# A transformer block on eight cores: the common order of steps of all engines is written anew

**Trace summary.** How to read it: one execution, slowest core, us unless ns; L and a number is a source line. 1 busy time by engine, 2 the same in 40 slices (tenths; PEclk the granted TensorE clock), 3 DMA queues, 4 the chain that set the end, 5 groups by cost and what they waited for, 6 DMA issues and landing times.

```text
span 191.7 us, 4646 instructions; the slowest of 8 cores (187.5 to 191.7 us)
## 1 busy us (share of the span) xinstructions
PE 170.0 (89%) x1857; PEld 107.5 (56%) x1857; DVE 152.7 (80%) x291; ACT 113.5 (59%) x182; POOL 92.0 (48%) x119
## 2 busy tenths in 40 slices
PE   8764699798998699999999989999999999998980
PEld 5551355443444354445646544566887887886860
DVE  7699999799989477797388999764868897986753
ACT  3230016668796535968784896998745755855400
POOL 6069526280050600037479278891571970953611
PEclk9997579999999957999999999999999999999998
DMA  5632305216200200520200200000000000000020
GB/s 128 153 99 56 110 1 134 65 56 140 57 5 0 87 0 0 142 55 3 84 3 0 89 2 4 1 3 0 3 0 0 5 0 3 0 0 2 18 68 27
DMA packets 12080, 7.69 MB, mean 40 GB/s; under 512 B 1929, under 2 KB 11914, under 8 KB 12058
## 3 DMA queue, kind: packets, MB, share of 16 engines
q1 hardware_dynamic: 11770, 7.06, 13.6%
q10 hardware_dynamic: 288, 0.33, 0.8%
HBM read 3.65 MB, written 0.52 MB: 22 GB/s over the span
## 4 chain that ended last, share of the span: by engine, by line
PE 51%; DVE 27%; ACT 10%; issue 7%; DMA 3%; POOLq 0%; POOL 0%; ACTq 0%; DVEq 0%
PE psum L582 13%; DVE mx L865 12%; PE psum L702 10%; PE psum L686 5%; ACT pt L543 5%; PE psum L660 5%; PE psum L656 4%; DMA pt<-in_w_a 3%; DVE hid L921 3%; PE psum L726 2%; DVE rot L847 2%; PE psum L711 2%; PE psum L773 2%; PE psum L587 2%; PE psum L755 2%
## 5 line engine op out<-in xcount | busy, mean ns | idle before, releaser
L543 ACT ACTIVATE pt<-psum 128x1024 f32<-128x1024 f32 (+1 forms) x64 | 55.8, 917 | 12.7 <-PE psum L686 12.6
L865 DVE TENSOR_REDUCE mx<-psum 128x4 bf16<-128x1024 f32 x32 | 37.1, 1218 | 2.3 <-PE psum L656 2.2
L868 DVE TENSOR_REDUCE mx<-psum 128x6 bf16<-128x768 f32 x32 | 29.4, 954 | 8.8 <-PE psum L660 8.6
L656 PE MATMUL psum<-qk 31*128 31x256 f16 (+1 forms) x256 | 23.3, 277 | 8.8 <-DVE mx L865 2.4
L484 POOL TENSOR_TENSOR cuts<-hid,cuts 128x1024 f16<-128x1024 f32 x11 | 23.3, 2134 | 16.0 <-ACT cuts L568 16.0
L463 POOL TENSOR_SCALAR_AFFINE_SELECT pt<-pt 128x512 f32<-128x512 f32 x32 | 20.2, 642 | 21.7 <-ACT pt L543 21.1
L702 PE MATMUL psum<-pt,v 128*32 128x256 f32 (+1 forms) x512 | 30.1, 358 | 0.1
L469 POOL TENSOR_TENSOR rstd<-ve,halfc 128x2 f32<-128x2 f32 (+1 forms) x12 | 9.8, 816 | 34.4 <-DVE ve L888 20.0
L921 DVE TENSOR_TENSOR hid<-hid,psum 128x1024 f32<-128x1024 f32 x16 | 19.0, 1216 | 6.0 <-ACT hid L559 3.8
L582 PE MATMUL psum<-xs,w1s 128*128 128x256 f16 x192 | 22.6, 273 | 0.0
L686 PE MATMUL psum<-qk 32*128 32x256 f16 (+1 forms) x256 | 19.6, 263 | 1.2 <-DVE mx L865 0.7
(11 more groups left out here) (115 smaller groups left out, 261.8 us busy)
## 6 DMA issues: line engine op xcount, KB each, us to landing
qk<-qs SPq DMA_DIRECT2D x24, 128.0 KB, 2.2
hid<-in_w SPq DMA_DIRECT2D x8, 128.0 KB, 2.7
w2s<-in_w SPq DMA_DIRECT2D x8, 128.0 KB, 2.8
xin<-in_x SPq DMA_DIRECT2D x4, 128.0 KB, 5.0
out<-z SPq DMA_DIRECT2D x4, 128.0 KB, 1.8
ropes<-in_rope SPq DMA_DIRECT2D x1, 256.0 KB, 4.6
pt<-in_w_a ACTq DMA_DIRECT2D x1, 192.0 KB, 5.8
pt<-in_w_b SPq DMA_DIRECT2D x1, 192.0 KB, 3.5
```

The costliest lines, as they stand in the source:

```text
L543: act.activation(pt[pt_at[at] % PT_SLOTS][:, :, 0:n], src, ACT.Exp, scale=SCALE).then_inc(a_free, 1)
L656: last = pe.matmul(ps[:, to:to + keys], qk[u][g:g + DATA, q, 0, qt * P:(qt + 1) * P], qk[u][g:g + DATA, q, 1, 0:keys], start=s == "A" or q ...
L865: dve.tensor_reduce(mx[u][:, 1:3, heads], ps[:, :].rearrange("p (h t n) -> p t h n", t=TILES, h=2), AX.X, ALU.max).then_inc(d_free, 1)
L868: dve.tensor_reduce(mx[u][:, :, heads], blocks, AX.X, ALU.max).then_inc(d_free, 1)
```

**Timings so far.**

| what | value |
|---|---|
| time, median of 3 runs | 190.87 us (190.67 to 190.92) |
| span of the profiled execution, slowest core | 191.7 us |
| spans of the eight cores | 187.5 to 191.7 us |
| TensorE busy | 170.0 us (89%) |
| VectorE busy | 152.7 us (80%) |
| ScalarE busy | 113.5 us (59%) |
| GpSimd busy | 92.0 us (48%) |
| mean granted TensorE clock, by core | 0.949 to 0.968 |

**Task.**

```python
# x: (32, 256, 128); 16 heads of 8; 8 experts of 256, top 2
x = layernorm(x + attn_rope(x))          # first attention (A), no mask
y = x + causal_attn(layernorm(x, ln1_w)) # second attention (B)
y = y + moe_mlp(layernorm(y, ln2_w))     # experts (M)
x = layernorm(x + y)

def moe_mlp(x):
    probs = softmax(x @ router_w)
    rw, sel = top_k(probs, 2); rw = rw / rw.sum(-1)
    h = gelu(einsum('nc,ecf->enf', x, w1e))      # every expert
    y_all = einsum('enf,efc->nec', h, w2e)
    return (take_along_axis(y_all, sel) * rw).sum(1)
```

**Patch.** Only `ORDER` is changed: it is the same steps in another order, without `W busy 10` and `W busy 11`. All ten fillers that are left stand ahead of `A exp 0 4`, where before seven stood in the first attention and five in the second attention and the experts. Blocks of experts of sequence 0 (`up 0 0` to `up 0 2`, a gate, a cut) and its routing now stand among the exponentials of sequences 2 and 3 of stage B, where before the first Gelu came after the last exponential. The splitting of the experts' first weights (`W split 3`) moves to between the attentions, and the ends of the list differ in where `M end 1`, `M gate 3 3` and `M proj 2` stand. The banks follow from the new list by the same rule.

```diff
--- before.py
+++ after.py
@@ -42,42 +42,42 @@
 ORDER = """
-A in 0 | W vals 0 | W busy 0 | W load 0 | A pack 0 | W load 1 | W split 0 | A pack 1 | W split 1 | A split 0
-W vals 1 | W wide 0 | W busy 1 | A split 1 | A xpb 0 | A qk 0 0 | A in 1 | A qk 0 1 | A in 2 | A qk 1 0 | A qk 1 1
...
-A max 0 6 | A max 0 7 | A xpb 1 | A max 1 0 | A qk 2 0 | A qk 2 1 | W load 2 | W busy 2 | A mt 0 0 | A max 1 1
-W busy 3 | A mt 0 1 | W vals 2 | A max 1 2 | A max 1 3 | W busy 4 | W load 3 | W busy 5 | A exp 0 0 | A max 1 4
-A exp 0 1 | A max 1 5 | A v 2 | A exp 0 2 | A max 1 6 | A qk 3 0 | A exp 0 3 | A exp 0 4 | W load 4 | A max 1 7
-A xpb 2 | W busy 6 | A pack 2 | A qk 3 1 | A exp 0 5 | A max 2 0 | A pv 0 0 | A mt 1 0 | A exp 0 6 | A max 2 1
...
-B mt 1 0 | B exp 0 6 | B exp 0 7 | A ut 3 | W busy 7 | B v 1 | B v 2 | A ot 3 | B pv 0 2 | B pv 0 3 | B exp 1 0
-B exp 1 1 | B max 2 0 | B exp 1 2 | B max 2 1 | B exp 1 3 | B max 2 2 | B exp 1 4 | B exp 1 5 | B pack 3 | A proj 3
-B pv 1 0 | B max 2 3 | B exp 1 6 | B ut 0 | W busy 8 | W busy 9 | A z 3 | B exp 1 7 | B max 2 4 | B in 3 | B pv 1 1
-B max 2 5 | B qk 3 | B max 2 6 | B max 2 7 | W split 3 | W busy 10 | B pv 1 2 | B pv 1 3 | B mt 2 0 | B ut 1
-W split 4 | B ot 0 | B max 3 0 | B v 3 | B exp 2 0 | B max 3 1 | B ot 1 | B exp 2 1 | B max 3 2 | B exp 2 2
...
-B exp 2 6 | B exp 2 7 | B proj 0 | B pv 2 1 | B mt 3 1 | B exp 3 0 | B exp 3 1 | B pv 2 2 | B pv 2 3 | B exp 3 2
-B exp 3 3 | B z 0 | B ut 2 | B exp 3 4 | B proj 1 | B exp 3 5 | M in 0 | B pv 3 0 | B exp 3 6 | B exp 3 7 | B pv 3 1
-M logits 0 | M up 0 0 | M up 0 1 | M rank 0 | M route 0 | M tanh 0 | B z 1 | M up 0 2 | B pv 3 2 | M turn 0 | B pv 3 3
-M gate 0 0 | M gate 0 1 | M in 1 | W busy 11 | M cut 0 0 | M gate 0 2 | B ut 3 | M cut 0 1 | M cut 0 2 | M up 0 3
-B ot 2 | M up 1 0 | M logits 1 | M tanh 1 | M gate 0 3 | M rank 1 | M route 1 | M down 0 0 | M up 1 1 | M down 0 1
...
-M turn 3 | M gate 3 0 | M gate 3 1 | M gate 3 2 | M end 0 | M cut 3 0 | M end 1 | M cut 3 1 | M down 2 3 | M up 3 2
-M up 3 3 | M down 3 0 | M gate 3 3 | M proj 2 | M down 3 1 | M down 3 2 | M down 3 3 | M end 2 | M proj 3 | M end 3
+W vals 0 | W split 0 | W load 0 | W vals 1 | A in 0 | W split 1 | W busy 0 | A qk 0 0 | A qk 0 1 | A in 1 | W bias 0
+W wide 0 | W busy 1 | A split 0 | W busy 2 | A pack 0 | A in 2 | W load 1 | W split 2 | A qk 1 0 | A in 3 | A qk 1 1
+W busy 3 | A max 0 0 | A max 0 1 | W busy 4 | A max 0 2 | W busy 5 | A max 0 3 | W busy 6 | A max 0 4 | A qk 2 0
+A xpb 0 | A v 0 | A mt 0 0 | A v 1 | A pack 1 | A qk 2 1 | A v 2 | W load 2 | A max 0 5 | W vals 2 | A xpb 1
+W busy 7 | A max 0 6 | A exp 0 0 | A max 0 7 | W busy 8 | A exp 0 1 | A max 1 0 | A max 1 1 | A mt 0 1 | A exp 0 2
+A max 1 2 | W busy 9 | A max 1 3 | A v 3 | A exp 0 3 | A split 1 | A max 1 4 | A pv 0 0 | A exp 0 4 | A max 1 5
...
+A z 2 | W split 3 | A pv 3 0 | B mt 0 0 | B pack 2 | A exp 3 6 | A pv 3 1 | A exp 3 7 | A pv 3 2 | B exp 0 0
...
+B in 3 | B ot 0 | B max 2 3 | B exp 1 2 | B exp 1 3 | B proj 0 | B qk 3 | B exp 1 4 | B exp 1 5 | B max 2 4 | B pv 1 0
+B pv 1 1 | B exp 1 6 | B z 0 | B max 2 5 | M in 0 | B exp 1 7 | B pack 3 | B max 2 6 | B max 2 7 | M up 0 0
+M logits 0 | B max 3 0 | B mt 2 0 | M rank 0 | W split 4 | B max 3 1 | M up 0 1 | M route 0 | M tanh 0 | M up 0 2
+B max 3 2 | B exp 2 0 | B max 3 3 | B max 3 4 | M turn 0 | B pv 1 2 | B pv 1 3 | B exp 2 1 | M gate 0 0 | B exp 2 2
+B max 3 5 | B exp 2 3 | B ut 1 | M cut 0 0 | B pv 2 0 | B exp 2 4 | B max 3 6 | B mt 3 0 | B ot 1 | B v 3 | B exp 2 5
+B exp 2 6 | B max 3 7 | B pv 2 1 | B exp 2 7 | M gate 0 1 | B exp 3 0 | B exp 3 1 | B proj 1 | B pv 2 2 | B mt 3 1
+B pv 2 3 | B exp 3 2 | B exp 3 3 | M down 0 0 | M cut 0 1 | B z 1 | B ut 2 | M in 1 | B exp 3 4 | B exp 3 5 | B pv 3 0
+B pv 3 1 | M logits 1 | B ot 2 | B exp 3 6 | B exp 3 7 | M tanh 1 | M rank 1 | M gate 0 2 | M down 0 1 | M route 1
+M up 0 3 | B proj 2 | B pv 3 2 | B z 2 | M turn 1 | M cut 0 2 | B pv 3 3 | M up 1 0 | B ut 3 | M in 2 | M gate 0 3
+M gate 1 0 | M gate 1 1 | M up 1 1 | B ot 3 | M logits 2 | M down 0 2 | M rank 2 | M cut 1 0 | M down 0 3 | M tanh 2
...
+M cut 3 1 | M gate 3 2 | M gate 3 3 | M down 2 1 | M down 2 2 | M down 2 3 | M up 3 2 | M end 1 | M up 3 3
+M down 3 0 | M down 3 1 | M proj 2 | M end 2 | M down 3 2 | M down 3 3 | M proj 3 | M end 3
 """
```

More of the change, by code:

```diff
@@ L44 @@
 ORDER = """
-A in 0 | W vals 0 | W busy 0 | W load 0 | A pack 0 | W load 1 | W split 0 | A pack 1 | W split 1 | A split 0
-W vals 1 | W wide 0 | W busy 1 | A split 1 | A xpb 0 | A qk 0 0 | A in 1 | A qk 0 1 | A in 2 | A qk 1 0 | A qk 1 1
-A v 0 | W split 2 | A in 3 | W bias 0 | A max 0 0 | A max 0 1 | A max 0 2 | A v 1 | A max 0 3 | A max 0 4 | A max 0 5
-A max 0 6 | A max 0 7 | A xpb 1 | A max 1 0 | A qk 2 0 | A qk 2 1 | W load 2 | W busy 2 | A mt 0 0 | A max 1 1
-W busy 3 | A mt 0 1 | W vals 2 | A max 1 2 | A max 1 3 | W busy 4 | W load 3 | W busy 5 | A exp 0 0 | A max 1 4
@@ L50 @@
-A exp 0 1 | A max 1 5 | A v 2 | A exp 0 2 | A max 1 6 | A qk 3 0 | A exp 0 3 | A exp 0 4 | W load 4 | A max 1 7
-A xpb 2 | W busy 6 | A pack 2 | A qk 3 1 | A exp 0 5 | A max 2 0 | A pv 0 0 | A mt 1 0 | A exp 0 6 | A max 2 1
-A max 2 2 | A pv 0 1 | A exp 0 7 | A max 2 3 | A pv 0 2 | A max 2 4 | A pack 3 | A exp 1 0 | A max 2 5 | A pv 0 3
-A exp 1 1 | A max 2 6 | W load 5 | W load 6 | A exp 1 2 | A split 2 | A exp 1 3 | A max 2 7 | A ut 0 | A exp 1 4
-A v 3 | A mt 2 0 | A max 3 0 | A ot 0 | A exp 1 5 | A max 3 1 | A pv 1 0 | A max 3 2 | A exp 1 6 | A max 3 3
@@ L55 @@
[L55 to L59, removed]
@@ L60 @@
-A exp 3 4 | A pv 3 1 | B mt 0 0 | W load 9 | A exp 3 5 | B max 1 0 | A xpb 3 | B max 1 1 | A exp 3 6 | B max 1 2
-B max 1 3 | B exp 0 0 | A proj 2 | A exp 3 7 | B pack 2 | A pv 3 2 | B exp 0 1 | B max 1 4 | B max 1 5 | A pv 3 3
-B exp 0 2 | B exp 0 3 | A z 2 | B max 1 6 | B in 2 | B pv 0 0 | B exp 0 4 | B exp 0 5 | B max 1 7 | B qk 2 | B pv 0 1
-B mt 1 0 | B exp 0 6 | B exp 0 7 | A ut 3 | W busy 7 | B v 1 | B v 2 | A ot 3 | B pv 0 2 | B pv 0 3 | B exp 1 0
-B exp 1 1 | B max 2 0 | B exp 1 2 | B max 2 1 | B exp 1 3 | B max 2 2 | B exp 1 4 | B exp 1 5 | B pack 3 | A proj 3
@@ L65 @@
-B pv 1 0 | B max 2 3 | B exp 1 6 | B ut 0 | W busy 8 | W busy 9 | A z 3 | B exp 1 7 | B max 2 4 | B in 3 | B pv 1 1
-B max 2 5 | B qk 3 | B max 2 6 | B max 2 7 | W split 3 | W busy 10 | B pv 1 2 | B pv 1 3 | B mt 2 0 | B ut 1
-W split 4 | B ot 0 | B max 3 0 | B v 3 | B exp 2 0 | B max 3 1 | B ot 1 | B exp 2 1 | B max 3 2 | B exp 2 2
-B max 3 3 | B exp 2 3 | B exp 2 4 | B max 3 4 | B exp 2 5 | B max 3 5 | B max 3 6 | B mt 3 0 | B pv 2 0 | B max 3 7
-B exp 2 6 | B exp 2 7 | B proj 0 | B pv 2 1 | B mt 3 1 | B exp 3 0 | B exp 3 1 | B pv 2 2 | B pv 2 3 | B exp 3 2
@@ L70 @@
-B exp 3 3 | B z 0 | B ut 2 | B exp 3 4 | B proj 1 | B exp 3 5 | M in 0 | B pv 3 0 | B exp 3 6 | B exp 3 7 | B pv 3 1
-M logits 0 | M up 0 0 | M up 0 1 | M rank 0 | M route 0 | M tanh 0 | B z 1 | M up 0 2 | B pv 3 2 | M turn 0 | B pv 3 3
-M gate 0 0 | M gate 0 1 | M in 1 | W busy 11 | M cut 0 0 | M gate 0 2 | B ut 3 | M cut 0 1 | M cut 0 2 | M up 0 3
-B ot 2 | M up 1 0 | M logits 1 | M tanh 1 | M gate 0 3 | M rank 1 | M route 1 | M down 0 0 | M up 1 1 | M down 0 1
-B proj 2 | M down 0 2 | M turn 1 | B ot 3 | M cut 1 0 | M gate 1 0 | B z 2 | M gate 1 1 | M cut 1 1 | M down 0 3
@@ new lines @@
+W busy 7 | A max 0 6 | A exp 0 0 | A max 0 7 | W busy 8 | A exp 0 1 | A max 1 0 | A max 1 1 | A mt 0 1 | A exp 0 2
+A max 1 2 | W busy 9 | A max 1 3 | A v 3 | A exp 0 3 | A split 1 | A max 1 4 | A pv 0 0 | A exp 0 4 | A max 1 5
+A pv 0 1 | A exp 0 5 | A pack 2 | A max 1 6 | A max 1 7 | A exp 0 6 | A qk 3 0 | A exp 0 7 | W vals 3 | W load 3
+A qk 3 1 | A max 2 0 | A mt 1 0 | A max 2 1 | A pv 0 2 | A pv 0 3 | A xpb 2 | A max 2 2 | A exp 1 0 | A ut 0
+A exp 1 1 | A exp 1 2 | A pack 3 | W load 4 | A max 2 3 | A split 2 | A max 2 4 | A pv 1 0 | A exp 1 3 | A max 2 5
@@ new lines @@
+A max 2 6 | A ot 0 | A pv 1 1 | A exp 1 4 | W load 5 | A max 2 7 | A split 3 | A exp 1 5 | A proj 0 | A mt 2 0
+W load 6 | A exp 1 6 | A exp 1 7 | A max 3 0 | A max 3 1 | A z 0 | A pv 1 2 | A exp 2 0 | A max 3 2 | A pv 1 3
+B in 0 | A max 3 3 | A exp 2 1 | A exp 2 2 | A ut 1 | B v 0 | A exp 2 3 | A max 3 4 | A max 3 5 | B qk 0 | A ot 1
+A exp 2 4 | A pv 2 0 | W load 7 | A max 3 6 | A proj 1 | A exp 2 5 | A pv 2 1 | A exp 2 6 | A max 3 7 | B pack 0
+A exp 2 7 | A pv 2 2 | A z 1 | B max 0 0 | B max 0 1 | W load 8 | A mt 3 0 | W load 9 | A pv 2 3 | B max 0 2 | B in 1
@@ new lines @@
+A ut 2 | A exp 3 0 | B max 0 3 | B qk 1 | A ot 2 | A exp 3 1 | B max 0 4 | A exp 3 2 | B max 0 5 | A exp 3 3
+B max 0 6 | A exp 3 4 | B max 0 7 | A exp 3 5 | A proj 2 | B v 1 | B max 1 0 | B pack 1 | B max 1 1 | B max 1 2
+A z 2 | W split 3 | A pv 3 0 | B mt 0 0 | B pack 2 | A exp 3 6 | A pv 3 1 | A exp 3 7 | A pv 3 2 | B exp 0 0
+B exp 0 1 | B max 1 3 | B in 2 | A pv 3 3 | B exp 0 2 | B max 1 4 | A ut 3 | A xpb 3 | B qk 2 | B exp 0 3 | B exp 0 4
```

(11 more changed lines are left out.)

**Predicted.** TensorE was taken to bound the kernel where the change acts, at full clock. 190.9 - 3.4 (fillers) + 0.8 (table loads) - 0.5 (idle) = 187.8 us, plus 0.7 us for new waits gives 188.5 us, range 185.8 to 191.8 us.

**After the run.** The edit cost 2.0% of the run time.

The changed kernel is slower. Its median is 195.83 us against 190.92 us for the kernel before, and the ratio is 1.020, with a 95% interval of 1.0147 to 1.0254. (The ratio leaves out executions in which a die ran at a lower clock, so it is smaller than that of the medians.) The forecast was 188.5 us, and faster.

What follows compares the result with a forecast made beforehand.

Steps and rivals of the forecast that it cites:

- Fillers: Part from 95 us that TensorE bounds: taking out the five fillers there removes 3.4 us from the chain of waits.
- The clock in the back: Part from 95 us that TensorE bounds: taken as at full clock, with no clock loss in the sum.
- the sentence on how the change could turn out slower: A second low-clock stretch in the TensorE-bound part, 3.4 us, and both table loads fully on the path: 193.0 us.
- Idle time in the back: From 95 to 132 us: moved expert work fills part of TensorE's 1.9 us idle time; 0.5 us counted as won.
- new waits: Waits from an order that differs everywhere: an estimated 0.7 us added.
- Table loads: Gelu blocks among the exponentials: two more ScalarE table changes, 1.28 us each; 0.8 us of 2.6 us reaches the path.
- The front: First attention: three fillers come back where TensorE waits for VectorE's maxima; nothing counted for them.
- one dip of the front, at 67 us: Low-clock stretch at 67 us, granted 0.66 for 10 us, costing 3.4 us; without it the time is about 185.
- The rival account: Experiments' second theory: some 5 us of clock is lost anyway, only moved into the TensorE-bound part; no chance given.

**Why the prediction was wrong.**

The main cause: the new order puts short VectorE operations, on which TensorE waits next, beside GpSimd's long subtractions, and they last until the subtraction ends. In the back, from 95 to 170 us, TensorE then idles for 9.7 us, against 2.6 us before, and after the idle stretches its granted clock falls, on the slowest core to 0.60 for 5 us. That costs 5.6 us more on the mean of the cores (busy time times one less the granted clock, the clock loss); before, nothing was lost there. This is shown by a run that changed only the size of GpSimd's instructions: with each subtraction in pieces of 128x256 the new order took 184.85 us against 191.80 us of the kernel before on the same chip, with 4.0 us idle and no clock lost in that part. As ratios that is 0.961 (0.9493 to 0.9723) against 1.020, about 11 us; the idle time and the clock together account for 9.7 - 4.0 + 5.6 = 11.3 us.

- **Fillers: 3.4 us off the path by taking five filler steps out of the back.** This was the largest term, and it failed. It was read from the chain of waits, which goes through the fillers at 1.34 us for two. With the five late fillers taken out of the kernel before, alone, the time did not change (ratio 0.999, 0.994 to 1.0044, so at most 1.1 us was won); TensorE's idle time from 95 to 170 us rose by 2.7 us for 3.4 us of products removed. A piece of the chain is what the engine did before the next link. It is not proof that the next link would have started earlier without it.
- **The clock in the back.** The sum took the full clock of the part from 95 to 180 us as given. A dip there stood only in the sentence on how the change could turn out slower, at 3.4 us and 193.0 us in all. The mechanism of that sentence came true, and was larger: the dips cost 5.6 us on the mean of the cores, and idle time came with them. Forty-two more products that nothing reads, put into four of the waits, took the clock loss from 130 to 180 us from 3.5 us to 0.0 us and the time was at 1.013 (1.0096 to 1.0154) of the kernel before in place of 1.020 (1.0147 to 1.0254): no slower for all that was added.
- **Idle time in the back: 0.5 us won, and 0.7 us for new waits.** Together 0.2 us more, and it rose by 7.1 us. These two terms and the clock above are the step that failed most: over 12 us of idle time and clock loss came where the sum had 0.2 us. The forecast asked whether TensorE had work among the exponentials, and not what the routing of sequence 0 and the normalisations now stand beside. Moving only the step with GpSimd's subtraction on the second experts' weights (4.06 us) away from the routing brought an operation of 128x16 elements from 3.13 us to 0.17 us, and the wait of 3.0 us behind it went. The time was at 1.013 (1.0081 to 1.0181), as a new wait of 4.5 us came where the step went.
- **Table loads: 0.8 us of 2.6 us.** The trace after shows the two more loads, 1.28 us each: four against two. (The kernel before has one near its start besides the one for its first Gelu, which the forecast took as the only one.) What they cost was not isolated, but the kernel with GpSimd's subtractions in pieces has all four and is the fastest, so they are not the main thing that made the new order slower.
- **The front: nothing counted.** This missed the largest gain. The new order up to `M in 0` (about 97 us), with the old order behind it, took 187.36 us against 190.99 us (ratio 0.978, 0.9716 to 0.9842). In the trace of the changed kernel TensorE has 4.7 us less idle time and 4.1 us less clock loss up to 95 us. The forecast had named one dip of the front, at 67 us, as one that might go, at 3.4 us. It went, but it stood on only four of the eight cores. Most of what the clock gave back is the loss ahead of 40 us, which all cores had: 3.9 us before and 0.8 us after, on the mean (0.8 to 1.7 us in the four kernels that share this front). How much of the front's gain is due to the fillers moved forward and how much to the order was not separated.

The rival account, that the chip takes the same clock time from the kernel wherever it stands, fell with the run of the new front and the old back: on no core did it lose clock from 95 to 170 us. Left open is why the new back behind the old front took 210.8 to 216.3 us; a wait of 6.9 us for a normalisation, which neither whole list has, is part of it, and from 95 to 170 us it had 15.8 us of idle time and 6.6 us of clock loss.

Lines of the changed kernel for the gap and the clock behind it (TensorE's busy time in 5 us, then the clock):

```profile
130.00:135.00 5.00, 4.73 (x63) 1.00 0.01 3
135.00:140.00 5.00, 3.14 (x15) 0.72 0.00 0
140.00:145.00 5.00, 5.00 (x31) 0.60 0.01 2
```

The wait of 2.13 us at 136 us is followed by 5 us in which TensorE is busy throughout at 0.60. That is a mean of its two levels, 1.2 and 2.4 GHz: the first 2.5 us of it were granted 0.50 throughout. The gap costs 1.9 us of idle time there and 0.9 + 2.0 us of clock. The Trainium skill, page "TensorE: Matmul & The Clock Gate", section "What's actually happening", says that throttled is the default state and that activity releases it; the run with filled waits agrees, with 3.5 us of loss from 130 to 180 us turned into 0.0 us.

**What to carry to other kernels.**

When an order of steps is changed, look in the timeline at what each short VectorE operation will run beside, and keep GpSimd's instructions on SBUF short where VectorE's results are awaited: here pieces of 0.68 us in place of 2.1 and 4.1 us were worth 11 us of 195.8 us. Price an idle gap of 1.5 to 3 us in a part that TensorE bounds at its own length plus the clock behind it (1.3 to 6.4 us by core after the same wait of 3.0 us), and don't count a filler as path because the chain of waits goes through it: take it out alone. Whether the pieces also help the old order was not tried; VectorE was busy for 152.7 us there, and for 153.8 us in the new order with pieces, so there was little of this kind to win.

**What the runs showed of the hardware that was not expected.**

GpSimd held VectorE up by whole instructions. Operations of VectorE that take 0.17, 0.34 and 0.28 us alone took 3.13, 2.16 and 2.23 us beside a GpSimd subtraction with two SBUF inputs, and ended within 0.2 us of its end; beside pieces of 0.675 us none of these operations took over 0.83 us on any core. The other way round nothing was seen: GpSimd's eleven subtractions of 128x1024 took 2.12 to 2.15 us each. The Trainium skill, page "SBUF — State Buffer", section "Who interferes with whom", says that the two engines share one pair of ports, which is an exclusive lock held for the whole instruction; the ends of the operations above agree. It also says that a VectorE instruction with at most one SBUF input, outside the two-port modes, does not contend. The row maxima from PSUM agree: the 32 of 128x768 elements took at most 961 ns in the changed kernel and before. The normalisation of 2.16 us reads one tensor from SBUF beside its mean and scale; in which mode it ran the traces don't show.

TensorE's clock fell behind most gaps of 1.5 to 3 us, and the loss fell in the work behind the gap and not in the gap. Its size was no constant: after the same wait of 3.0 us the eight cores of the changed kernel lost 1.3 to 6.4 us, and with four other waits filled 0.0 to 6.2 us. Where no single wait was over 1.0 us, in four kernels, nothing was lost from 95 to 170 us, with up to 5.3 us of idle time in all.
